# Attention over pairs of key tiles, with one score ring and queries split once a batch

**Trace summary.** One profiled execution on the slowest core, in us unless ns is written; L12 is line 12 of the kernel. 1 busy time (PEld: TensorE's weight loads), 2 busy tenths in 40 slices (PEclk: granted clock), 3 DMA queues, 4 the chain that ended last, 5 costly groups with the idle time before them and its releaser, 6 DMA issues.

```text
span 3527.5 us, 48919 instructions
## 1 busy us (share of the span) xinstructions
PE 2965.1 (84%) x12817; PEld 2478.4 (70%) x12817; DVE 2928.6 (83%) x3555; ACT 1677.6 (48%) x2914; POOL 1670.8 (47%) x1030
## 2 busy tenths in 40 slices
PE   7975887777775998998798999879999978989896
PEld 4865555555554887887587887768788867778785
DVE  4237999999998599998769988967989995899998
ACT  5132443333333455555445555545555554555554
POOL 2001998888886044444414444522444450344445
PEclk9987777777776999999899999999999989999998
DMA  5001221112222001000200000020000001000100
GB/s 163 0 0 33 56 59 55 55 55 57 60 59 66 31 1 32 16 16 16 69 1 16 16 16 16 16 69 1 17 16 16 16 26 59 1 16 16 31 16 16
DMA packets 78321, 114.04 MB, mean 32 GB/s; under 512 B 18466, under 2 KB 75106, under 8 KB 78178
## 3 DMA queue, kind: packets, MB, share of 16 engines
q1 hardware_dynamic: 78210, 112.72, 10.7%
HBM read 66.61 MB, written 25.69 MB: 26 GB/s over the span
## 4 chain that ended last, share of the span: by engine, by line
PE 43%; DVE 29%; issue 21%; ACT 4%; DVEq 2%; POOL 1%; DMA 1%; SPq 0%; ACTq 0%; POOLq 0%
PE ps L1070 42%; DVE p_lo L993 9%; DVE row_max L986 5%; DVE buf L893 4%; DVE xq_f L940 3%; DVE p_f L1043 2%; DVE buf L910 2%; DVE buf L901 2%; ACT scores L701 1%; POOL buf L550 1%; ACT p_f L707 1%; ACT xp_f L678 1%; DVE stats L915 1%; DVE xq_hi L740 1%; ACT x_res L717 0%
## 5 line engine op out<-in xcount | busy, mean ns | idle before, releaser
L572 POOL TENSOR_TENSOR p_sum<-p_f,p_sum 128x448 f32<-128x448 f32 (+1 forms) x644 | 853.0, 1325 | 838.8 <-ACT p_f L707 835.4
L1043 DVE TENSOR_TENSOR p_f<-scores,max_b 128x448 f32<-128x448 f32 (+1 forms) x700 | 751.8, 1081 | 70.1 <-DVE p_lo L993 5.7
L1070 PE MATMUL ps<-staged,path_w 98*128 98x448 f32 x1792 | 600.2, 494 | 200.1 <-DVE buf L893 167.0
L1070 PE MATMUL ps<-p_hi,v_hi 128*128 128x448 f32 (+1 forms) x1400 | 567.2, 405 | 215.5 <-DVE p_lo L993 215.1
L550 POOL TENSOR_TENSOR buf<-buf,buf 128x896 f32<-128x896 f32 x308 | 688.3, 2236 | 105.8 <-ACT buf L663 86.5
L1070 PEld LDWEIGHTS ps<-staged,path_w 98*128 98x128 f32 x1792 | 436.6, 261 | 363.8 <-DVE buf L893 287.6
L707 ACT ACTIVATE p_f<-p_f 128x448 f32<-128x448 f32 (+1 forms) x700 | 401.4, 573 | 515.6 <-DVE p_f L1043 510.5
L1070 PE MATMUL ps<-xq_hi,t_hi 128*128 (+1 forms) x1400 | 547.9, 391 | 5.1 <-DVE v_lo L959 5.1
L893 DVE SCALAR_TENSOR_TENSOR buf<-ps,buf 128x896 f32<-128x896 f32 x504 | 521.5, 1082 | 28.0 <-PE ps L1070 25.9
L663 ACT ACTIVATE buf<-ps 128x896 f32<-128x896 f32 x336 | 308.1, 919 | 480.6 <-PE ps L1070 451.0
L1070 PE MATMUL ps<-p_lo,v_hi 128*128 128x448 f32 (+1 forms) x1400 | 534.0, 381 | 0.0
(11 more groups left out here) (149 smaller groups left out, 3272.0 us busy)
## 6 DMA issues: line engine op xcount, KB each, us to landing
xq_f<-s_spill SPq DMA_DIRECT2D x30, 448.0 KB, 4.5
x_ring<-in_x SPq DMA_DIRECT2D x28, 448.0 KB, 4.3
staged<-y_hi SPq DMA_DIRECT2D x224, 56.0 KB, 1.9
x_again<-in_x SPq DMA_DIRECT2D x28, 448.0 KB, 3.5
s_spill<-buf SPq DMA_DIRECT2D x28, 448.0 KB, 3.2
x_res<-s_spill SPq DMA_DIRECT2D x28, 448.0 KB, 4.3
out<-o_buf SPq DMA_DIRECT2D x28, 448.0 KB, 2.7
xp_f<-s_spill SPq DMA_DIRECT2D x12, 896.0 KB, 5.5
```

Source lines behind the costliest of these rows:

```text
L572: pool.tensor_tensor(p_sum[0:m, :], p_f[0:m, i % PRING], (p_f[0:m, 0] if i == 1 else p_sum[0:m, :]), ALU.add)\
L1043: dve.tensor_tensor(p_f[0:m, i % PRING], scores[0:m, i], max_b[0:m, :], ALU.subtract).then_inc(sub_done, 1)
L1070: return nc.tensor.matmul(out, lhsT, rhs, start=start, stop=stop)
```

**Timings so far.**

| what | value |
|---|---|
| median of 3 runs | 3528.99 us (3505.47 to 3531.29) |
| span of the profiled execution | 3527.5 us |
| TensorE matmul busy | 2965.1 us (84%) |
| VectorE busy | 2928.6 us (83%) |
| ScalarE busy | 1677.6 us (48%) |
| GpSimd busy | 1670.8 us (47%) |
| moved by DMA | 114.04 MB |
| first and last column of maxima | 1218.6 us, 3455.3 us |

**Computes.**

```python
# layer 0: 1x1 conv, BN, relu; grouped 3x3 conv, BN, relu; 32 paths of 4 -> 256, BN, relu, summed, + x; BN
s = jnp.sum(y, axis=1) + x
return _bn_nchw(s, g4, be4)
...
# layer 1
xt = x.reshape(B, C, N)                        # B=4, C=256, N=3136
q = jnp.einsum('oc,bcn->bon', Wq, xt)
k = jnp.einsum('oc,bcn->bon', Wk, xt)
v = jnp.einsum('oc,bcn->bon', Wv, xt)
energy = jnp.einsum('bon,bom->bnm', q, k)
attn = jax.nn.softmax(energy, axis=-1)
out = jnp.einsum('bcm,bnm->bcn', v, attn).reshape(B, C, H, W)
return gamma * out + x
```

**Modification.** Key tiles are taken as one single tile and twelve pairs (13 groups); VectorE, ScalarE and GpSimd work on a whole group in one instruction of up to 2x448 columns. The scores of a group lie in two PSUM banks. There is one ring of 16 slots in SBUF: scores are evacuated into a slot, and the subtraction and the exponential work in place in it; the copy of the maxima to SBUF (max_b) and the buffer p_f are gone. The subtraction reads the maxima from PSUM, and the running maximum reads the scores from PSUM. The running maximum and the sum have two columns of 448 each, joined once a stage (by VectorE) and by the summing matmuls. The pieces of x that the projection normalizes and splits are written to DRAM (normalized, high, low), and queries and residual are loaded from there; VectorE's split of queries and ScalarE's normalization of the residual are gone. The ring lies over the projection's buffers, and the folded weights over the ring of p_hi, so the weights are reloaded from DRAM for each batch. The inverses of the sums are formed inside the next stage. Loops over batches and chunks are unrolled in the program.

```diff
+GROUPS = [(0,)] + [(i, i + 1) for i in range(1, NMT, 2)]
+NG = len(GROUPS)
+GROWS = [MT[t[0]] for t in GROUPS]
+LAG = 3
+SLOTS = NG + LAG
 PRING = 3
...
-    scores = place("scores", [PART, NMT, CHUNK])
-    p_f = place("p_f", [PART, PRING, CHUNK])
-    p_hi = place("p_hi", [PART, PRING, CHUNK], F32R)
+    scores = place("scores", [PART, SLOTS, 2, CHUNK])
+    p_hi = place("p_hi", [PART, PRING, 2, CHUNK], F32R)
...
+    aw = place("aw", [PART, 4, HALVES, CIN], F32R, at=ring_p_at)
...
+            def spill_piece(b, q):
+                w, at = PIECES[q], b * PIX + q * PIECE
+                sp.wait_ge(xp_split, b * len(PIECES) + q + 1)
+                for t, spill in ((xp_f, s_spill), (xp_hi, xhi_spill), (xp_lo, xlo_spill)):
+                    sp.dma_start(spill[:, :, at:at + w], t[q % 2][:, :, 0:w].bitcast(F32))\
+                      .then_inc(xp_spilled[q % 2], 16)
...
+            def load_queries(b, j):
+                n = b * NCH + j
+                if n >= 2:
+                    sp.wait_ge(qk_done, (n - 1) * NG)
+                sp.wait_ge(*spilled_with(b, j // 2))
+                for t, spill in ((xq_hi, xhi_spill), (xq_lo, xlo_spill)):
+                    sp.dma_start(t[:, n % 2].bitcast(F32),
+                                 spill[:, :, b * PIX + j * CHUNK:b * PIX + (j + 1) * CHUNK])\
+                      .then_inc(xq_loaded[n % 2], 16)
...
         # scalar
+            def stage(g, ahead):
+                for k in range(NG):
+                    n = group_no(g, k)
+                    act.wait_ge(sub_done, n + 1)
+                    A(slot_of(g, k), slot_of(g, k), ACT.Exp).then_inc(exp_done, 1)
+                    if ahead:
+                        evac(g + 1, k)
+                    act.wait_ge(exp_done, n + 1)
+                    if n >= PRING:
+                        act.wait_ge(pv_done, n - PRING + 1)
+                    A(ring_of(p_hi, g, k), slot_of(g, k), ACT.Copy).then_inc(hi_done, 1)
+            for b in range(BATCH):
+                project(b)
+                for q in (2, 3):
+                    act.wait_ge(*spilled_with(b, q))
+                for k in range(NG):
+                    evac(b * NCH, k)
...
         # vector
-                dve.tensor_tensor(row_max[0:m, :], scores[0:m, i],
-                                  scores[0:m, 0] if i == 1 else row_max[0:m, :], ALU.max)\
+                dve.tensor_tensor(row_max[0:m], score_banks(g, k), so_far, ALU.max)\
+                    .then_inc(max_done, 1)
...
-                            dve.tensor_tensor(p_f[0:m, i % PRING], scores[0:m, i], max_b[0:m, :],
-                                              ALU.subtract).then_inc(sub_done, 1)
+                dve.tensor_tensor(slot_of(g, k), slot_of(g, k),
+                                  ps[0:m, BANK_MAX:BANK_MAX + 1, 0:CHUNK].to_broadcast([m, w, CHUNK]),
+                                  ALU.subtract).then_inc(sub_done, 1)
...
-                            prep(g + 2, lambda t: xq_slot(t, g % 2))
+            def low(g, k):
+                dve.wait_ge(hi_done, group_no(g, k) + 1)
+                dve.tensor_tensor(ring_of(p_lo, g, k), slot_of(g, k),
+                                  ring_of(p_hi, g, k).bitcast(F32), ALU.subtract)\
+                    .then_inc(lo_done, 1)
...
         # tensor
+            def qk(g, k):
+                n, first = group_no(g, k), g % NCH == 0
+                if k == 0:
+                    pe.wait_ge(xq_loaded[g % 2], (g // 2 + 1) * 32)
+                if k >= 2 or not first:
+                    p = n - 2
+                    pe.wait_ge(s_evac, p + 1)
+                    pe.wait_ge(max_done, p // NG * NG + p % NG)
...
+            def stage(g, ahead, late):
+                for k in range(NG + LAG):
+                    if ahead and k < NG:
+                        qk(g + 1, k)
+                    if late and k == AT_SUM_UP:
+                        sum_up(g - 1)
+                    if late and k == AT_SPREAD:
+                        spread_inverses(g - 1)
+                    if k >= LAG:
+                        pv(g, k - LAG)
+                    if ahead and k == NG + LAG - 2:
+                        turn_max(g + 1)
+                if ahead:
+                    spread_max(g + 1)
```

More of the change, by code:

```diff
@@ L181, in conv_attention_kernel @@
     assert max(l0_end, l1_end) <= nc.sbuf_usable_end, (l0_end, l1_end, nc.sbuf_usable_end)
+    aw = place("aw", [PART, 4, HALVES, CIN], F32R, at=ring_p_at)
+    at_hi, at_lo, wv_hi, wv_lo = (aw[:, i] for i in range(4))
     xp_f = [place(f"xp_f{i}", [PART, HALVES, PIECE], at=scores_at + i * 3 * HALVES * PIECE * 4)
@@ L313, in conv_attention_kernel @@
     xp_split = sem("xp_split")
+    xp_spilled = [sem(f"xp_spilled{i}") for i in range(2)]
     proj_done = sem("proj_done")
@@ L316, in conv_attention_kernel @@
     proj_lo = sem("proj_lo")
-    xq_loaded = sem("xq_loaded")
-    xq_step = sem("xq_step")
-    xq_split = sem("xq_split")
+    xq_loaded = [sem(f"xq_loaded{i}") for i in range(2)]
     xr_loaded = sem("xr_loaded")
-    xr_normed = sem("xr_normed")
     qk_done = sem("qk_done")
@@ L366, in _ @@
         def _(sp):
-            for free in (out_stored, s_stored[0], s_stored[1]):
+            for free in (s_stored[0], s_stored[1]):
                 sp.sem_inc(free, 16)
@@ L455, in _, with load_piece @@
             sp.wait_ge(bn4_ready, 1)
[L457 to L460, removed]
+            def load_piece(b, q):
+                w = PIECES[q]
+                if q >= 2:
+                    sp.wait_ge(*spilled_with(b, q - 2))
+                at = b * PIX + q * PIECE
+                sp.dma_start(xp_f[q % 2][:, :, 0:w], s_spill[:, :, at:at + w])\
+                  .then_inc(xp_loaded[q % 2], 16)
@@ L480, in batch @@
[L480 to L495, removed]
@@ L497, in _ @@
-            batch(0, True)
-            with sp.Fori(1, BATCH) as b:
-                batch(b, False)
+            sp.wait_ge(aw_stored, 16)
+            for b in range(BATCH):
+                if b:
+                    sp.wait_ge(lo_done, b * NCH * NG)
+                    sp.wait_ge(sum_added, b * NCH * NSUM)
+                load_piece(b, 0)
+                load_piece(b, 1)
+                if b:
+                    sp.wait_ge(pv_done, b * NCH * NG)
+                sp.dma_start(aw.rearrange("p a k c -> p a (k c)").bitcast(F32), aw_spill)\
+                  .then_inc(aw_loaded, 16)
+                for q in range(len(PIECES)):
+                    spill_piece(b, q)
+                    if q + 2 < len(PIECES):
+                        load_piece(b, q + 2)
+                    if q == 0:
+                        load_queries(b, 0)
+                        load_queries(b, 1)
+                        if b:
+                            store_out(b - 1, NCH - 1)
+                        load_residual(b, 0)
+                for j in range(NCH):
+                    if j + 2 < NCH:
+                        load_queries(b, j + 2)
+                    if j:
+                        store_out(b, j - 1)
+                        load_residual(b, j)
@@ L557, in add_residual @@
             def add_residual(g):
-                pool.wait_ge(o_scaled, (g + 1) * HALVES)
-                pool.wait_ge(xr_normed, g * HALVES + HALVES)
+                pool.wait_ge(o_scaled, g + 1)
+                pool.wait_ge(xr_loaded, g * 16 + 16)
                 pool.tensor_tensor(o_buf[:, :, :], o_buf[:, :, :], x_res[:, :, :], ALU.add)\
                     .then_inc(out_added, 1)
[L563 to L573, removed]
-                        .then_inc(sum_added, 1)
-                    if late and i == AT_ADD:
-                        add_residual(g - 1)
@@ L578, in _, with sums @@
[L578 to L581, removed]
+            def sums(g, k):
+                if k == 2:
+                    if g:
+                        pool.wait_ge(l_done, g)
+                    pool.wait_ge(exp_done, group_no(g, 2) + 1)
+                    pool.tensor_tensor(p_sum[:, :, :], slot_of(g, 1), slot_of(g, 2), ALU.add)\
+                        .then_inc(sum_added, 1)
+                    pool.wait_ge(sum_added, g * NSUM + 1)
+                    pool.tensor_tensor(p_sum[:, 0:1], p_sum[:, 0:1], slot_of(g, 0), ALU.add)\
+                        .then_inc(sum_added, 1)
+                elif k > 2:
+                    m = GROWS[k]
+                    pool.wait_ge(exp_done, group_no(g, k) + 1)
+                    pool.wait_ge(sum_added, g * NSUM + k - 1)
+                    pool.tensor_tensor(p_sum[0:m], p_sum[0:m], slot_of(g, k), ALU.add)\
+                        .then_inc(sum_added, 1)
@@ L582, in _ @@
+            for b in range(BATCH):
+                for j in range(NCH):
+                    for k in range(NG):
+                        sums(b * NCH + j, k)
+                        if j and k == AT_ADD:
+                            add_residual(b * NCH + j - 1)
                 add_residual(b * NCH + NCH - 1)
@@ L670, in _, with project @@
```

(158 more changed lines are left out.)

262 lines of the change are left out of this document (91 added, 171 removed).

**Effect.** Run time went down by 8.3%.

The median of four executions went from 3527.66 us to 3240.62 us (3211.97 to 3249.53); the ratio is 0.917, with a 95% interval of 0.912 to 0.923. The two profiled executions have spans of 3527.5 and 3231.3 us.

What follows compares the result with a forecast made beforehand. VectorE was taken to bound the attention stages, with TensorE limiting after the change. 3529 - 214 (full stages) - 48 (last stages) + 40 (writes) = 3307, rounded to 3300 us, range 3235 to 3385.

Steps and rivals of the forecast that it cites:

- Which engine sets the pace: In a full attention stage: VectorE, busy 67.6 of 74.4 us, limits before the change; TensorE becomes the limit after it.
- The three operations of a pair: VectorE's subtraction, maximum and low part on two joined tiles: 3 x 1.08 = 3.25 us, before any waiting.
- The reason: VectorE's subtraction, both operands in SBUF, shows 1.37 us beside GpSimd's addition; an operation with a PSUM operand took 1.08 us.
- Full stages: Attention stages overlapping scores with the previous chunk's values: 65.5 us each instead of 74.4, 24 x 8.9 = 214 us saved.
- Last stage of a batch: Attention stage with values alone: about 47 us instead of 58.7, 48 us saved over four.
- The writes around the projection: Each batch writes 9.6 MB and reloads weights; waiting for spills costs 10 us a batch, 40 us in all.
- The query split: About 6 us of VectorE work a stage moves out; its gain is absorbed in the 65.5 us full stage.
- The low part: VectorE's third operation on a pair: up to 1 us waiting for GpSimd, giving under 4.4 us a pair against 5.16.
- The slower outcome: Low part waits GpSimd's whole 2.24 us and ScalarE slows PSUM reads: 79 us a stage, near 3660 us; slower given 0.02.
- The start of attention: The prediction counted the kernel as attention from 1219 us on.

**Why the prediction was right, and what its terms measured.**

The main cause: VectorE's subtraction and running maximum each had both inputs in SBUF and waited for GpSimd's additions of the exponentials; with one input in PSUM they wait no more, and TensorE sets the pace. Two runs show it. The two operands moved to PSUM in the old kernel, and nothing else, give 3239.01 us, 7.2% below the old kernel beside it; the whole change has 3240.62 us, 8.3% below. GpSimd's additions cut to 16 columns in the old kernel, with VectorE's instructions as they were, give 3234.55 us (7.4% below) and a subtraction of 0.62 us where it had shown 1.37. A third run agrees but is weaker: the two operands moved back to SBUF in the changed kernel give 3494.86 us, within 1% of the old kernel, yet there a smaller ring (up to 3.6 us a full stage) and a wait of TensorE that was no longer needed add to the loss.

- **Which engine sets the pace.** The prediction said VectorE before and TensorE after. VectorE's busy time fell from 67.6 to 44.7 us a full stage, TensorE is busy 64.4 of 64.4 us. The three operations of a pair were put at 3.25 us of VectorE and take 3.08 (2086.89 to 2089.97 us). Right. In the old kernel TensorE was listed as busy nearly as long (67.5 of 74.5 us) with the tails of its matmuls, so busy time alone would not tell which of the two led; that the stage fell to 65.6 us when only GpSimd's additions were cut does.
- **The reason.** It was read from two signs: the subtraction of 128x448 took 1.37 us, beside an addition of GpSimd, where the maximum of the same shape took 0.61 us; and an operation of the first layer with a PSUM operand had its 1.08 us in a stretch that GpSimd's additions filled. The trace bears out the second: GpSimd added from 903.04 to 910.21 us, and that operation took 1.09 us at 904.30 and 1.08 us at 908.19. The Trainium skill, "SBUF — State Buffer", section "Who interferes with whom", says that a DVE (VectorE) instruction with two SBUF inputs contends with a GpSimd instruction that reads SBUF, and one with at most one SBUF input outside the two-port modes does not. The traces agree: with PSUM operands the subtraction takes 0.62 us beside an addition, with SBUF operands a maximum of 896 columns took 2.32 us and ended 0.95 us after GpSimd's addition.
- **Full stages.** Forecast 65.5 us, 8.9 us less in each of 24, 214 us; measured 64.3 us, 10.3 less, 246 us. The 65.5 us came from taking 1.8 us off TensorE's busy time before (67.3 us) for pipeline tails beside gaps, and that was too little. That this alone sets the 64.3 us is my reading.
- **Last stage of a batch.** Forecast 12 us less (58.7 to 47, without the tail to the next projection), measured 17.6 us less (70 us over four, not 48). All of it lies before the last low part, 60.8 to 42.7 us. With single tiles and PSUM operands the whole stretch took 60.7 us, in the changed kernel 52.8; with single tiles and GpSimd's additions cut to 16 columns it took 55.5, so 5.2 of the 60.7 us went with GpSimd's additions. How much of the 7.9 us comes from the pairs was not tried. This and the full stage are the mis-sized terms.
- **The writes around the projection.** Forecast 10 us a batch, 40 us in all; measured 40.7 us, and 42.5 us come back with the writes left out.
- **The query split.** The prediction counted it as absorbed. Left out of the old kernel alone it gives 2.9 us a full stage. With the PSUM operands in and the split still in the stage, a full stage took 65.4 us, so there it lies almost wholly in VectorE's slack beside TensorE.
- **The low part.** Up to 1 us of waiting a pair was allowed for, since it keeps two SBUF inputs. On 896 columns it takes 1.18 us on average in the full stages, against 1.08 undisturbed; in the last stages 1.81 us, with 33 of 49 stretched to about 2 us.
- **The slower outcome.** A pair of 5.9 us was given if PSUM reads were slowed by ScalarE on the same banks. Nothing here tests that: the maximum waits by program for ScalarE's evacuation of the same scores. Its terms, 4.6 us more in each of 24 stages and 40 us for the writes, add up to 3680 us and not to the 3660 given. The start of attention was also put too late: 1219 us is the first maximum, and the first projection begins at 1141 us.

Beside the PSUM operands, the rest of the change nearly cancels. Against the old kernel with PSUM operands alone it gives 1.1 us in each of 24 full stages and 7.9 us in each of 4 last ones, 58 us, and takes 40 us in the projections for the writes; the net 18 us of the two traces is hidden by the first layer, which took 13 us more in the trace of the whole change. The pairs, the moved split, the late inverses and the unrolled program were not tried apart, so how the 58 us divide among them stays open.

The forecast of 3300 us was 59 us above the median. The sum before rounding, 3307 us, was 76 us above the profiled execution: the stages gave 55 us more than forecast (246 + 70 against 214 + 48), and 20 us came before the first projection, 15 of them in the first layer without any change to it. The median lies only 6 us above the lower end of the range (3235 us), and two of the four executions lie below it. The mechanism was right; that the number fell inside the range was in part luck.

**What to carry to other kernels.**

When one operation of VectorE shows two durations for the same shape, look at what GpSimd is doing at the longer ones before counting instructions. The wait is listed inside the operation's duration (1.37 us and no idle time before it), so a list of idle times does not show it. An input that already lies in PSUM may be read from there, if TensorE is made to wait for that read before it writes the bank again: this took a full stage from 74.6 to 65.4 us in a few lines, where a rewrite in pairs with SBUF operands stayed within 1% of the old kernel. Treating only the operation that shows the wait passes part of it to the next (3330 us with one, 3239 us with both). Not every operation with two SBUF inputs has to be treated: the low part kept them, and in the full stages the slack hid it.

**What the runs showed of the hardware.**

In the changed kernel the maximum and ScalarE's evacuation read the same two PSUM banks one after the other (the evacuation of 2089.87 us took 0.90 us, the maximum began at 2090.80). What reads at the same time would cost, no run shows. On 128x896 the maximum took 1.09 us from PSUM and the evacuation 0.91 us, against 0.95 us for ScalarE's exponential from SBUF.

GpSimd waits too. Its additions of 448 columns took 1.32 us on average where VectorE had two SBUF inputs, and 1.20 us with PSUM operands, 1.15 us at its steady pace. In the second half of the last stage of the changed kernel, where VectorE's low parts and GpSimd's additions meet each time, three additions took 8.87 us, 2.96 each, against 2.13 alone; the timelines of VectorE and of GpSimd there:

```profile
2149.56 2.02 DVE L1050 TENSOR_TENSOR p_lo<-scores,p_hi 128x896 fp32r<-128x896 f32 x1
2151.51 1.07 DVE L1044 TENSOR_TENSOR scores<-scores,ps 128x896 f32<-128x896 f32 x1
2152.50 2.02 DVE L1050 TENSOR_TENSOR p_lo<-scores,p_hi 128x896 fp32r<-128x896 f32 x1
2154.45 1.08 DVE L1044 TENSOR_TENSOR scores<-scores,ps 128x896 f32<-128x896 f32 x1
```

```profile
2150.59 8.87 POOL L633 TENSOR_TENSOR p_sum<-p_sum,scores 128x896 f32<-128x896 f32 x3
```

There the two engines take turns: in a period of 2.94 us (2149.56 to 2152.50) VectorE makes one low part and one subtraction and GpSimd one addition. From 2145.62 us to the end of the last low part neither has a gap to speak of (VectorE busy 17.64 and GpSimd 17.14 of 17.71 us), and so this limits the second half of that stage:

```profile
2145.62:2163.33 17.71, 16.89 (x80) 14.23 (x78) 17.64 (x12) 9.60 (x11) 17.14 (x7) 1.00 0.16 52
```
